# Attention over fields: two groups to a slot, later transposes and output products, and another order at the end

### What does this kernel compute?

```python
unary = inputs @ unary_w.T + unary_b                     # 2 heads
unary_weight = softmax(unary, axis=1)                    # over the 128 fields
query, key, value = (inputs @ w.T + b for each)          # 128 = 2 heads x 64
mu_query = query - query.mean(axis=1); mu_key = key - key.mean(axis=1)
pair_weight = softmax(mu_query @ mu_key.T / sqrt(64), axis=2)
output = (unary_weight + pair_weight) @ value + inputs @ res_w.T + res_b
# inputs (2048, 128, 128) f32; the heads are made by a plain reshape: head h takes fields 64h to 64h+63
```

### What does the change do?

Slots 0 to 55 are done in pairs. In a double slot TensorE makes both groups' scores, then two output products, then values, projections and transposes of both groups. A transpose now comes one double slot after its scores, an output product two (groups `s-5`, `s-4` and `s-7`, `s-6`). Scores and transposes of odd groups share one pair of banks, those of even groups another; odd output products use the projection bank. Means and token weights move to the output bank. The order of VectorE, ScalarE, GpSimd and the DMA queue follows. Slots 56 to 63 stay single, with the longer lag, and the end is rewritten with alternating banks.

```diff
+        SINGLE = GROUPS - SPAN
+        LATE = SINGLE - 3
         def score_banks(c):
-            return vru_banks if late(c) and c % 2 == 1 else s_banks
+            if c % 2 == 1:
+                return s_banks
+            return vru_banks if late(c) else t_banks
+        def turn_banks(d):
+            if d in (GROUPS - 3, GROUPS - 1):
+                return vru_banks
+            return s_banks if d % 2 == 1 and d < SINGLE - 5 else t_banks
+        def output_bank(d):
+            if d >= GROUPS - 6:
+                return o_bank if d % 2 == 1 else qk_bank
+            return qk_bank if d % 2 == 1 and d < SINGLE - 7 else o_bank
...
 # TensorE
+            for s in range(0, SINGLE, 2):
+                j, ua, ub = s % SPAN, s + SPAN, s + SPAN + 1
+                if exists(s - 3):
+                    scores(s - 3)
+                if exists(s - 2):
+                    scores(s - 2)
+                if exists(s - 7):
+                    weighted(s - 7)
+                if exists(s - 6):
...
+                    weighted(s - 6)
+                values(ua, 0)
+                wait(pe, o_copied, s - 6)
+                project(s, QUERY)
+                if exists(s - 5):
+                    turn_attn(s - 5, 0)
+                    turn_attn(s - 5, 1)
+                if j != 4:
+                    wait(pe, o_copied, s - 5)
...
+                project(s, KEY)
+                values(ua, 1)
+                project(s + 1, QUERY)
+                values(ub, 0)
+                if exists(s - 4):
+                    turn_attn(s - 4, 0)
+                    turn_attn(s - 4, 1)
+                project(s + 1, KEY)
+                values(ub, 1)
+            for s in range(SINGLE, GROUPS):
+                j, t = s % SPAN, s - 5
+                scores(s - 3)
+                project(s, QUERY)
...
+                weighted(s - 7)
+                turn_attn(t, 0)
+                turn_attn(t, 1)
+                project(s, KEY)
...
             scores(b)
-            weighted(a - 1)
-            turn_attn(a, 0)
-            turn_attn(a, 1)
+            weighted(a - 3)
             scores(c)
-            scores(d)
-            weighted(a)
-            turn_attn(b, 0)
-            turn_attn(b, 1)
-            weighted(b)
-            turn_attn(c, 0)
-            turn_attn(c, 1)
-            weighted(c)
+            for t in (a - 1, a, b, c):
+                turn_attn(t, 0)
+                turn_attn(t, 1)
+                weighted(t - 1)
+                if t == a - 1:
+                    scores(d)
             turn_attn(d, 0)
             turn_attn(d, 1)
+            weighted(c)
             weighted(d)
 # VectorE
+            for s in range(0, SINGLE, 2):
...
+                    maxima(ca)
+                    maxima(cb)
+                    inverse(ca, 0)
+                    output(da)
+                    output(db)
+                    inverse(ca, 1)
+                wait(dve, offset_ready, span(s))
+                centre(s, QUERY)
+                values(ua, 0)
+                    inverse(cb, 0)
...
+                centre(s, KEY)
+                values(ua, 1)
+                    inverse(cb, 1)
+                centre(s + 1, QUERY)
+                values(ub, 0)
...
+                    sums(s + SPAN + 2)
+                centre(s + 1, KEY)
+                values(ub, 1)
+                    sums(s + SPAN + 3)
```

More of the change, by code:

```diff
@@ L206, in load, with token_values @@
                 sp.dma_start(x_in[:, t % X_RING, :, :], x[t]).then_inc(x_loaded[t % X_RING], DMA)
+            def token_values(t):
+                first = max(t, 0)
+                n = min(t + 1, GROUPS - 1) - first + 1
+                sp.wait_ge(vru_copied, 2 * (first + n))
+                wait(sp, o_ready, t - V_RING + 2)
+                to, of = (first + 1) % V_RING, (first + 1) % VR_RING
+                for g in range(NH):
+                    for h in range(NH):
+                        sp.dma_start(v[half(h), to:to + n, g, :, :],
+                                     vr[half(g), of:of + n, h, :, :]).then_inc(v_crossed[(t + 1) // 2 % 2], DMA)
             def store(e):
@@ L210, in store, with cross, load_on @@
                 sp.dma_start(out[e], o_sb[:, e % OUT_RING, :, :]).then_inc(out_stored[e % OUT_RING], DMA)
[L212 to L223, removed]
+            def cross(s):
+                sp.wait_ge(qk_copied, 2 * s + 2)
+                sp.dma_start(qk[half(0), s % QK_RING, :, :, 1, :],
+                             qk[half(1), s % QK_RING, :, :, 0, :]).then_inc(qk_crossed[s % QK_RING], DMA)
+                sp.dma_start(qk[half(1), s % QK_RING, :, :, 1, :],
+                             qk[half(0), s % QK_RING, :, :, 2, :]).then_inc(qk_crossed[s % QK_RING], DMA)
+            def load_on(t):
+                sp.wait_ge(lo_ready, t - X_RING + 1)
+                wait(sp, xsum_ready, t - X_RING + 1 - scalar_sums(t - X_RING))
+                wait(sp, xsum_share_ready, scalar_sums(t - X_RING))
+                load(t)
             sp.dma_start(wvru[:, :], w_vru).then_inc(wvru_loaded, DMA)
@@ L233, in _ @@
                 load(t)
[L235 to L240, removed]
-                if exists(s):
[L243 to L257, removed]
+            for s in range(FIRST + 1, 0):
+                load_on(s + SPAN + X_RING)
+            for s in range(0, SINGLE, 2):
+                if s >= 4:
+                    token_values(s - 5)
+                for t in (s + SPAN + X_RING, s + SPAN + X_RING + 1):
+                    if exists(t):
+                        load_on(t)
+                if exists(s - 7):
+                    store(s - 7)
+                if exists(s - 6):
+                    store(s - 6)
+                cross(s)
+                cross(s + 1)
+            for s in range(SINGLE, GROUPS + 7):
+                if s % 2 == 0 and exists(s - 5):
+                    token_values(s - 5)
+                if s < GROUPS - 2:
+                    store(s - 7)
+                if exists(s):
+                    cross(s)
+                if s >= GROUPS - 2:
+                    store(s - 7)
             for r in range(OUT_RING):
@@ L341, in exponentials, with token_exponentials, split @@
                 last.then_inc(exp_done, 1)
[L343 to L348, removed]
+            def token_exponentials(s):
+                act.wait_ge(u_max_ready, span(s))
+                for h in range(NH):
+                    nc.scalar.activation(u_exp[:, h, :], logits_turned(s)[:, h, :], ACT.Exp,
+                                         bias=u_neg_max[:, h:h + 1], scale=1.0,
+                                         accum_out=u_sum[:, h:h + 1]).then_inc(u_exp_done, 1)
+            def split(a):
+                high_part(a)
+                if on_scalar(a):
+                    sums(a)
+            for s in range(FIRST, 0):
+                split(s + SPAN + 1)
                 if s == FIRST + 2:
@@ L353, in _ @@
                     nc.scalar.copy(wqk_hi[:, :, :], wqk[:, :, :]).then_inc(wqk_hi_ready, 1)
[L354 to L365, removed]
+            split(SPAN + 1)
+            for s in range(0, SINGLE, 2):
+                for c in (s - 3, s - 2):
+                    if exists(c):
+                        exponentials(c, 0)
+                        exponentials(c, 1)
+                if exists(s - 5):
+                    attn_t_copy(s - 5, 0)
+                    attn_t_copy(s - 5, 1)
+                if s % SPAN == 0:
+                    token_exponentials(s)
+                for a in (s + SPAN + 2, s + SPAN + 3):
+                    if exists(a):
+                        split(a)
+                if exists(s - 4):
+                    attn_t_copy(s - 4, 0)
+                    attn_t_copy(s - 4, 1)
+            for s in range(SINGLE, GROUPS):
+                if s % SPAN == 1:
+                    token_exponentials(s)
+                exponentials(s - 3, 0)
+                exponentials(s - 3, 1)
+                attn_t_copy(s - 5, 0)
+                attn_t_copy(s - 5, 1)
             for c in (GROUPS - 3, GROUPS - 2, GROUPS - 1):
@@ L446, in attn_t_copy @@
                 nc.vector.tensor_copy(attn_t[:, d % 2, 2 * pair:2 * pair + 2, :, :].rearrange("p b g n -> p (b g n)"),
[L447 to L478, removed]
@@ new lines, in token_weights_copy, with offsets @@
+            def token_weights_copy(s):
+                dve.wait_ge(unary_turned, span(s))
+                nc.vector.tensor_copy(unary[:, s // SPAN % 2, :, :], weights_turned(s)).then_inc(unary_copied, 1)
+            def offsets(n, s):
+                dve.wait_ge(mean_ready, span(n))
+                wait(dve, qk_copied, 2 * (n - SPAN))
+                nc.vector.scalar_tensor_tensor(
+                    offset[:, n // SPAN % 2, :, :, :].rearrange("p w g b -> p w (g b)"),
+                    means(s),
+                    -1.0 / N,
+                    b_centred[:, :].unsqueeze(2).broadcast_to([A, 2, NH * SPAN_BS]),
```

(151 more changed lines are left out.)

150 lines of the change are left out of this document (82 added, 68 removed).

### What does the profiler show before the change?

The page is one execution under the profiler, slowest core; times in us unless marked ns, Lnnn a source line. Parts: engine busy times, 40 slices in busy tenths (PEclk is TensorE's granted clock), DMA queues, the critical chain, the costliest instruction groups (busy, mean ns, idle before and its releaser), DMA issues.

```text
span 422.8 us, 13500 instructions; the slowest of 8 cores (419.7 to 422.8 us)
## 1 busy us (share of the span) xinstructions
PE 410.7 (97%) x4828; PEld 362.7 (86%) x4828; DVE 359.6 (85%) x818; ACT 298.9 (71%) x1342; POOL 301.5 (71%) x581
## 2 busy tenths in 40 slices
PE   8899999999999999999999999999999999999985
PEld 7776889898998989899899889989999898777874
DVE  1888888988899898998889889898889988677785
ACT  5845767866786686777678667767767866777883
POOL 5913878778768777877777787687778777666672
PEclk9999999999999999999999999999999999999999
DMA  7436666666655677656657756566765635455673
GB/s 183 130 85 162 151 168 160 188 162 182 184 145 164 175 194 177 168 152 172 173 166 198 175 161 191 150 161 168 199 176 162 166 91 138 127 149 152 144 188 118
DMA packets 104948, 68.26 MB, mean 161 GB/s; under 512 B 71857, under 2 KB 88498, under 8 KB 104882
## 3 DMA queue, kind: packets, MB, share of 16 engines
q1 hardware_dynamic: 104882, 67.40, 59.9%
HBM read 17.04 MB, written 16.78 MB: 80 GB/s over the span
## 4 chain that ended last, share of the span: by engine, by line
PE 88%; DVE 5%; ACT 3%; POOL 2%; issue 1%; DMA 1%; POOLq 0%; DVEq 0%; SPq 0%
PE s_banks L569 15%; PE o_bank L605 15%; PE t_banks L583 12%; PE qk_bank L544 9%; PE vru_banks L555 7%; PE qk_bank L545 6%; PE vru_banks L556 6%; PE qk_bank L546 6%; PE vru_banks L557 6%; ACT attn L338 3%; DVE vr L403 2%; POOL attn L282 1%; PE t_banks L530 1%; DVE neg_max L416 1%; DVE qk L387 1%
## 5 line engine op out<-in xcount | busy, mean ns | idle before, releaser
L282 POOL TENSOR_SCALAR attn<-attn,row_inv,unary 128x128 f32<-128x128 f32 x504 | 218.9, 451 | 99.0 <-DVE row_inv L422 99.0
L338 ACT ACTIVATE attn<-s_banks,neg_max 128x128 f32<-128x128 f32 x472 | 166.2, 378 | 94.7 <-DVE neg_max L416 93.8
L338 ACT ACTIVATION_READ_ACCUMULATOR attn<-s_banks,neg_max 128x1 f32 x472 | 102.3, 217 | 0.0
L387 DVE TENSOR_TENSOR qk<-qk_bank,offset 128x512 f32<-128x512 f32 x128 | 88.1, 688 | 14.2 <-PE qk_bank L546 5.5
L416 DVE TENSOR_REDUCE neg_max<-s_banks 128x4 f32<-128x512 f32 x118 | 75.9, 685 | 21.6 <-PE s_banks L569 21.6
L271 POOL TENSOR_TENSOR x_lo<-x_in,x_hi 128x512 fp32r<-128x512 f32 x64 | 81.6, 1279 | 14.8 <-ACT x_hi L314 14.8
L403 DVE TENSOR_TENSOR vr<-vru_banks,bvru 128x512 f32<-128x512 f32 x120 | 81.2, 677 | 4.5 <-PE vru_banks L557 3.1
L605 PE MATMUL o_bank<-v,attn_t 128*64 128x64 f32 x2048 | 73.8, 225 | 1.1 <-ACT attn_t L332 0.7
L605 PEld LDWEIGHTS o_bank<-v,attn_t 128*64 128x64 f32 x2048 | 65.0, 138 | 11.1 <-issue 4.6
L555 PE MATMUL vru_banks<-wvru_hi,x_lo 128*128 128x258 f32 x240 | 68.9, 287 | 2.1 <-DVE u_logit L409 1.4
L332 ACT COPY attn_t<-t_banks 128x512 f32<-128x512 f32 x123 | 68.4, 635 | 2.2 <-PE t_banks L583 2.2
(11 more groups left out here) (65 smaller groups left out, 438.7 us busy)
## 6 DMA issues: line engine op xcount, KB each, us to landing
x_in<-x SPq DMA_DIRECT2D x64, 256.0 KB, 3.2
qk<-qk SPq DMA_DIRECT2D x128, 128.0 KB, 2.9
v<-vr SPq DMA_DIRECT2D x128, 128.0 KB, 2.8
out<-o_sb SPq DMA_DIRECT2D x64, 256.0 KB, 2.7
wvru<-w_vru SPq DMA_DIRECT2D x1, 129.0 KB, 2.0
wqk<-w_qk SPq DMA_DIRECT2D x1, 128.0 KB, 4.0
b_row<-b_vru SPq DMA_DIRECT2D x1, 1.0 KB
bqk<-b_qk SPq DMA_DIRECT2D x1, 2.0 KB, 4.2
```

The source lines that it names most:

```text
L282: last = nc.gpsimd.tensor_scalar(attn[:, c % ATTN_RING, g, b, :], attn[:, c % ATTN_RING, g, b, :], row_inv[:, c % ROW_RING, g, b:b + 1], u ...
L338: last = nc.scalar.activation(attn[:, c % ATTN_RING, g, b, :], score_banks(c)[:, g * BANK + b * N:g * BANK + (b + 1) * N], ACT.Exp, bias=n ...
L387: nc.vector.tensor_tensor(qk[:, s % QK_RING, which, :, 0:NH + 1:2, :].rearrange("p b g f -> p g b f"), qk_bank[:, :].rearrange("p (b g f) ...
```

### How fast was the old version?

| what | value |
|---|---|
| median of 3 (lowest to highest) | 424.59 us (423.26 to 424.84) |
| profiled execution, its time | 424.59 us |
| its span, slowest core (cores: 419.7 to 422.8) | 422.8 us |
| granted TensorE clock, all cores | 0.998 to 1.000 |
| busy: TensorE, VectorE, ScalarE, GpSimd | 410.7, 359.6, 298.9, 301.5 us |
| 189 to 241 us of the span: TensorE, VectorE | 52.00, 46.60 us busy of 52 |
| one group: scores to the next scores | 201.76 to 207.85 us, so 6.09 us |

### What happened to the run time?

Run time went up by 4.0%.

The changed kernel takes 442.1 us (median of 4, 440.21 us at best) against 424.7 us, a ratio of 1.0405 (95% interval 1.0363 to 1.0447): 17.4 us slower by the medians and 17.2 us by the ratio, where 3.3 us faster had been forecast. Ratios leave disturbed runs out; where one lies among the four, the median stands too high, and the text then goes by the ratio.

What follows compares the result with a forecast made beforehand. TensorE was taken to set the time in the middle, VectorE close behind. The sum was 424.6 - 4.8 (fewer kind changes) + 3 (new waits) - 1.5 (end) = 421.3 us, between 416 and 428.

Steps and rivals of the forecast that it cites:

- 4.8 us saved in the middle: Middle, TensorE: three changes of matmul kind each way instead of four, about 0.17 us per double slot over 28.
- 3 us of new waits there: Middle: 0.1 us waiting for the projection bank at the second query projection, some at odd output products; 3 us in all.
- 1.5 us saved at the end: End: two more output products and one transpose, some 3 us, can fill TensorE's holes; half counted, 1.5 us.
- The start should lose little: Start of the run: little loss expected, with no figure of its own in the sum.
- The way that was named for the other side: Middle: projection waits for outputs behind both maxima on VectorE; waits exceeding the saving by 0.2 us per double slot: 428.7 us.

### Why was the prediction wrong?

The forecast was a gain of 3.3 us: 4.8 us saved in the middle, 3 us of new waits there, 1.5 us saved at the end, little lost at the start. Measured was a loss of 17.4 us (17.2 us by the ratio, which the differences below go by).

**The main cause is the in-order DMA queue, at both ends of the run.** The forecast weighed engines and banks and put the new order of the DMA queue, which the change also rewrote, at nothing. At the start the crossing of the first group's queries and keys, whose data was ready at about 28.2 us, stood behind two loads that waited for a late sum; it went out at 32.41 us. TensorE, whose new order wants these scores a slot earlier, waited 4.82 us for it. With that one transfer put ahead of the loads, and nothing else changed, the kernel took 7.7 us less (433.9 us). At the end the last group's values stood behind two stores, and TensorE waited 2.59 us for them; with that transfer alone put ahead of the stores the kernel took 4.0 us less (437.6 us). These two are 11.7 of the 17.2 us. Both edits together, with a swap on VectorE that alone brings nothing, took 10.2 us off.

**"The start should lose little": this step failed.** The start lost 8.7 us up to slot 8. Part of it is the clock: after the hole the granted clock was 0.50, TensorE's 1.2 GHz level, in 40 to 45 us, and the slot took 12.48 us; kept busy through the wait with unused matmuls, TensorE did the same slot at full clock in 9.10 us, and with the transfer put ahead of the loads in 9.06 us. So 3.4 us are the clock's, and 4.9 us the wait's, by which the first scores began later (36.82 against 31.89 us). The Trainium skill, "TensorE: Matmul & The Clock Gate", Part 1, calls the halved clock the default state of an idle TensorE, which activity releases; the trace agrees, with 1.00 before the hole and 0.50 after it.

**The end: half of the step was right, and a transfer undid it.** The forecast let the left-over products and transposes run in TensorE's holes and counted 1.5 us of gain. They do run there: with the last transfer early, the end takes 19.96 us with three more jobs in it, against 19.70 us before. But no gain is left even then, and as the change has it, the end takes 23.88 us.

**The middle: the waits were mis-sized, and the sum had the wrong sign.** The saving was put at 0.17 us per double slot, from changes of matmul kind. The trace shows more: scores and output products of two groups take 4.00 us where they took 4.36 us, and a projection behind values, without a change of kind, takes 0.69 us instead of 0.82 us. The new waits were put at 0.1 us, for one hand-over of the projection bank: the second query projection, which follows the first key projection with only half a group's values between, waits until VectorE has copied the bank. They are about 0.8 us, in three places. That hand-over costs 0.23 us (the values between the two take 0.94 instead of 0.71 us). The one before it, from the query to the key projection of the first group, now has only transposes in between and costs 0.22 us (1.02 instead of 0.80 us). The value banks cost some 0.3 us: TensorE has to wait with the second group's values until VectorE has copied the first group's out of them. Net, a double slot is 0.21 us longer than two slots before (12.58 against 12.37 us), 5.05 us over 24 of them, and VectorE's waits for the projections rose from 2.8 to 18.0 us in 200 us.

The runs tell the two kinds of bank apart, but none removes the waits. When VectorE's copies of the values were cut to a quarter of their columns, a double slot lost 0.28 us, at the value banks; the two steps at the projection bank stayed at 1.02 and 0.95 us, although VectorE stood idle for 0.75 us ahead of its copy and TensorE went on 0.06 us after it. So it is the chain of projection and copy (0.69 us) through one bank that holds these steps, and not VectorE's load; maxima of a quarter of the columns gave back 0.08 us. An output product put between the groups made the kernel 11.7 us slower (453.3 us), and copying values ahead of the projection brought no gain (442.9 us). That a second projection bank would bring back the time at that bank is not shown.

**The way that was named for the other side** was that the query projection would wait for VectorE's copies of the outputs, late behind both maxima, for 428.7 us. In the changed kernel that is 0.8 us in 200 us, on the weight loads. It is there in hiding, though: once the second output product no longer stood ahead of the projection, as in the kernel with the product put between the groups, the projection waited 1.02 us for just that copy.

A reading to keep: TensorE is "busy" for 51.71 of 52 us in the middle of the changed kernel and yet loses about 0.8 us of a double slot to waits. The Trainium skill, "Trainium Kernel Development and Optimization", Performance Expectations, calls matmul busy time a bad metric for how close a kernel is to the chip's limit, because matmuls are pipelined, and points to weight-load busy time instead; the trace agrees in that weight loads moved more, from 46.94 us (189 to 241 us, before) to 45.35 us, while matmul busy time fell by 0.29 us.

### What carries over to other kernels?

When a change reorders the engines, read the DMA queue's program order as closely as theirs: a transfer behind one that waits for a late semaphore goes out later than its own data asks (here 32.41 instead of 28.17 us), and in this kernel the damage was at the two ends, where TensorE had nothing else to do. A hole of a few microseconds on TensorE is priced with the half clock that follows it (here 4.8 us of hole and 3.4 us of clock). Judge TensorE by the distance between starts, step by step against the kernel before and over many slots, since small waits do not show in busy time or in lists of waits, and one slot can stand out (1.10 us in a step that mostly takes 0.9 us).

### What was not expected of the hardware?

- Scores and products of two groups, back to back on four different banks, took 1.00, 0.99, 0.98 and 1.03 us each in most double slots, and much the same on other cores; the same instructions took 1.08 to 1.10 us in the kernel before and in the changed kernel's end, also between fp32 neighbours (scores ahead of a product, 416.72 to 417.81 us). The change of matmul kind does not explain it, and no run was made for it.
- ScalarE's exponentials out of the transposes' banks took 434 ns each, out of the scores' banks 381 ns, with 276 against 220 ns for reading the accumulator. In the rows of one double slot the length creeps up from 0.36 to 0.46 us over the sixteen of them, across both pairs of banks, so the bank need not be the reason. ScalarE was not what TensorE waited for.
